# One 512-column product per tile and two additions on VectorE, in the value projection of a fused graph layer on Trainium2

## Chip, cores and metric

The kernel runs on one core of one Trainium2 chip. The metric is the device time of one execution in microseconds; lower is better. Times are medians of runs; the profile is of one execution.

## What is computed

For each of 8 batches of 1024 nodes with 256 features (x is 8 x 1024 x 256, float32):

```python
q = einsum('bnd,ed->bne', x, Wq);  k = einsum('bnd,ed->bne', x, Wk);  v = einsum('bnd,ed->bne', x, Wv)
rel = einsum('bnd,bmd->bnm', q, k)
rel = adjacency.T[None] * rel
rel = rel / norm(rel, axis=2, keepdims=True)
out = layernorm(x + einsum('bnm,bmd->bnd', rel, v), axis=-1)      # eps 1e-5
```

## The kernel before

The work is cut into 16 units, each half of the 1024 rows of one batch (512 rows, 4 tiles of 128). Every float32 operand of TensorE is split into a high and a low part of type fp32r, and a product A times B is computed as three matmuls, hi·hi, hi·lo and lo·hi, added up in PSUM.

In a unit u TensorE computes eight score tiles of 128 x 512 (`scores`, 6 matmuls of 512 columns each). VectorE multiplies each by the adjacency in place in PSUM (`mask`), ScalarE writes its high part (`split_rel`) and its square, VectorE writes the low part (`rel_split`), GpSimd adds up the squares (`add_square`), and TensorE multiplies the tile by x (`rel_x`, 6 matmuls) into two accumulating banks `zt`. `project_y` (twice per unit) prepares the left operand of the next unit's scores. Score and y tiles share four PSUM banks (`ring`).

The end of unit p = u-1 runs inside unit u: ScalarE and VectorE split `zt` into `zt_hi` and `zt_lo`; `norms` is one small matmul into the bank `fin[1]` that spreads the column sums of squares; VectorE copies the part of it that belongs to each partition (`keep_own`, line 848, which announces `own_kept`), reduces it (`norm_squares`), and GpSimd takes the power -1/2 (`rnorm`). TensorE's `finish(p, n)`, for each of the four row tiles n, multiplies z by Wv^T: 6 matmuls of 256 columns, with `zt_hi` or `zt_lo` as weights and the high part (`wv_hl[:, d, 0, :]`) or low part (`wv_hl[:, d, 1, :]`) of Wv^T streamed. VectorE's `add_x` adds rnorm times that to x in `xo`, and then computes mean and variance (`tile_stats`, `tile_aggr`, `variance`). GpSimd takes the inverse deviation (`inverse_deviation`, line 703). One unit later VectorE forms `shift_of` (line 892) and ScalarE normalises.

Before the change two row tiles share a `fin` bank (tiles 0 and 1 in `fin[0]`, 2 and 3 in `fin[1]`). `norms` writes `fin[1]`, so `finish` of tile 2 waits until `keep_own` has read it:

```python
if n == 2 and not at(w, LAST):
    pe.wait_ge(own_kept, w + 1)
```

All orders are written out by hand, one instruction stream per engine; waits hold everything behind them on the same engine. TensorE's order in a unit is scores 0, rel_x 6 and scores 1, rel_x 7 (of p), scores 2, project_y, scores 3, norms(p), rel_x 0, finish 0, finish 1, scores 4, rel_x 1, finish 2, finish 3, scores 5, rel_x 2, project_y, scores 6, rel_x 3, scores 7, rel_x 4, rel_x 5. VectorE reaches `keep_own` after mask 3 and, from the third unit on, after `shift_of(u - 2)`. Units alternate: even units split x for the next product on GpSimd in other places than odd units (in an odd unit `split_xt(u, k, 2)` follows `add_square(u, k, 2)`). The last unit has its own order (`last`), and its own projection uses the ring banks with the old form.

Of the kernel before, what the change touches and what calls it, by code (L numbers as in the profile page):

```python
# [40 lines left out]
def at(u, n):  # L41
    return isinstance(u, int) and u == n
# [41 lines left out]
def build(nc, x, xT, adj, wqk, wvT, out):  # L84
    ctx = ExitStack()
    with ctx:  # L86
# [92 lines left out]
        normsq_done = sem("normsq_done")  # L179
        rnorm_done = sem("rnorm_done")  # L180

        x_added = sem("x_added")
        stats_done = sem("stats_done")
        aggr_done = sem("aggr_done")
# [26 lines left out]
                return xo[i // 2][:, (i % 2) * 2:(i % 2 + 1) * 2, :]  # L211
            return raw[i // 2][:, (i % 2) * 2 * D:(i % 2 + 1) * 2 * D].rearrange("p (m d) -> p m d", m=2)

        def fin_of(w, n):
            if at(w, LAST):
                return ring[n][:, 0:D]
            return fin[n // 2][:, (n % 2) * D:(n % 2 + 1) * D]

        def zt_half(t, c):
            return t[:, :, c * D:(c + 1) * D]  # L220
# [79 lines left out]
        def _(pe):  # L300
# [112 lines left out]
            def finish(w, n):  # L413
                if at(w, LAST):
                    pe.wait_ge(zt_lo_done, w * KT + (n // 2 + 1))
                elif n == 0:
                    pe.wait_ge(zt_lo_done, w * KT + KT)
                    if at(w, 0):
                        pe.wait_ge(wv_hi_done, 1)
                        pe.wait_ge(wv_lo_done, 1)  # L420
                if n % 2 == 0 and not (at(w, 0) or at(w, LAST)):
                    pe.wait_ge(x_added, w * NT + (n + 2 - NT))
                if n == 2 and not at(w, LAST):
                    pe.wait_ge(own_kept, w + 1)
                n_ = slice(n * P, (n + 1) * P)
                o = fin_of(w, n)
                for d in range(KT):
                    mm(o, zt_hi[:, d, n_], wv_hl[:, d, 0, :], d == 0, False)
                    mm(o, zt_hi[:, d, n_], wv_hl[:, d, 1, :], False, False)
                    last = mm(o, zt_lo[:, d, n_], wv_hl[:, d, 0, :], False, d == KT - 1)  # L430
                last.then_inc(fin_full, 1)

            def first(u, k):
# [7 lines left out]
            def unit(u, k):  # L441
                p, kp = u - 1, (k - 1) % BODY
                w, kw = u + 1, (k + 1) % BODY
                scores(u, k, 0)
                rel_x(p, kp, 6)
                scores(u, k, 1)
                rel_x(p, kp, 7)
                scores(u, k, 2)
                project_y(w, kw, 0)
                scores(u, k, 3)  # L450
                norms(p)
                rel_x(u, k, 0)
                finish(p, 0)
                finish(p, 1)
                scores(u, k, 4)
                rel_x(u, k, 1)
                finish(p, 2)
                finish(p, 3)
                scores(u, k, 5)
                rel_x(u, k, 2)  # L460
                project_y(w, kw, 1)
                scores(u, k, 6)
                rel_x(u, k, 3)
                scores(u, k, 7)
                rel_x(u, k, 4)
                rel_x(u, k, 5)

            def last(u, k):
                p, kp = u - 1, (k - 1) % BODY
                scores(u, k, 0)  # L470
                rel_x(p, kp, 6)
                scores(u, k, 1)
                rel_x(p, kp, 7)
                scores(u, k, 2)
                scores(u, k, 3)
                scores(u, k, 4)
                norms(p)
                last_rel_x(0, 0)
                last_rel_x(0, 1)
                finish(p, 0)  # L480
                finish(p, 1)
                last_rel_x(1, 0)
                last_rel_x(1, 1)
                finish(p, 2)
                finish(p, 3)
                scores(u, k, 5)
                last_rel_x(2, 0)
                last_rel_x(2, 1)
                scores(u, k, 6)
                scores(u, k, 7)  # L490
                for m in range(3, MT):
                    last_rel_x(m, 0)
                last_rel_x(3, 1)
                last_rel_x(4, 1)
                norms(u)
                for m in range(5, MT):
                    last_rel_x(m, 1)
                for n in range(NT):
                    finish(u, n)
# [175 lines left out]
        def _(pool):  # L675
# [65 lines left out]
            def unit(u, k):  # L741
                odd = k % 2
                add_square(u, k, 1)
                if not odd:
                    split_xn(u, k, 1)
                add_square(u, k, 2)
                if odd:
                    split_xt(u, k, 2)
                inverse_norm(u - 1, (k - 1) % BODY)
                add_square(u, k, 3)  # L750
                if not odd:
                    split_xn(u, k, 2)
                add_square(u, k, 4)
                (split_xt if odd else split_xn)(u, k, 3)
                add_square(u, k, 5)
                if not odd:
                    split_xt(u, k, 0)
                add_square(u, k, 6)
                if odd:
                    split_xn(u, k, 0)  # L760
                else:
                    split_xt(u, k, 1)
                inverse_deviation(u - 1, (k - 1) % BODY, 0, NT, u)
                add_square(u, k, 7)

            def last(u, k):
                for j in (1, 2, 3):
                    add_square(u, k, j)
                inverse_norm(u - 1, (k - 1) % BODY)
                add_square(u, k, 4)  # L770
                inverse_deviation(u - 1, (k - 1) % BODY, 0, NT, u)
                for j in (5, 6, 7):
                    add_square(u, k, j)
                inverse_norm(u, k)
                pool.wait_ge(last_scaled, 1)
                pool.wait_ge(x_in[1], 16 * B)
                t = xo[k % 2][:, 1, :]
                nc.gpsimd.tensor_tensor(t, t, scaled, ALU.add).then_inc(last_added, 1)
                inverse_deviation(u, k, 0, 2, u + 1)
                inverse_deviation(u, k, 2, 4, u + 2)  # L780
# [6 lines left out]
        def _(dve):  # L787
# [67 lines left out]
                                        own_sum[:, :].rearrange("p (h t a) -> p t h a", h=2, t=NT),  # L855
                                        AX.XY, ALU.add).then_inc(normsq_done, 1)

            def add_x(w, kw, n):
                h = kw % 2

                dve.wait_ge(fin_full, w * NT + (n + 1 if at(w, LAST) else n // 2 * 2 + 2))
                if n == 0:
                    dve.wait_ge(rnorm_done, w + 1)
                    dve.wait_ge(x_in[h], w * 8 + (8 if h else 16))
                t = xo[h][:, n, :]
                nc.vector.scalar_tensor_tensor(t, fin_of(w, n), rnorm[h][:, n:n + 1], t,  # L866
                                               ALU.mult, ALU.add).then_inc(x_added, 1)

            def tile_stats(w, kw, n):
# [47 lines left out]
            def unit(u, k):  # L917
# [18 lines left out]
                keep_own(p)  # L936
                rel_split(u, k, 3)
                norm_squares(p)
                add_x(p, kp, 0)
                add_x(p, kp, 1)  # L940
                mask(u, k, 4)
                tile_stats(p, kp, 0)
                rel_split(u, k, 4)
                tile_stats(p, kp, 1)
                wait_stats(p, 0)
                add_x(p, kp, 2)
                tile_aggr(p, kp, 0)
                wait_stats(p, 1)
                add_x(p, kp, 3)
                tile_aggr(p, kp, 1)  # L950
                mask(u, k, 5)
                tile_stats(p, kp, 2)
                rel_split(u, k, 5)
                wait_stats(p, 2)
                tile_stats(p, kp, 3)
                tile_aggr(p, kp, 2)
                wait_stats(p, 3)
                y_split(w, kw, 1)
                tile_aggr(p, kp, 3)
                mask(u, k, 6)  # L960
                variance(p, kp, 0, NT)
                rel_split(u, k, 6)
                mask(u, k, 7)
                rel_split(u, k, 7)

            def last(u, k):
                p, kp = u - 1, (k - 1) % BODY
# [16 lines left out]
                keep_own(p)  # L984
                norm_squares(p)
                rel_split(u, k, 4)
                for n in (0, 2):
                    add_x(p, kp, n)
                    add_x(p, kp, n + 1)
                    tile_stats(p, kp, n)  # L990
                    tile_stats(p, kp, n + 1)
                    wait_stats(p, n + 1)
                    tile_aggr(p, kp, n)
                    tile_aggr(p, kp, n + 1)
                variance(p, kp, 0, NT)
                mask(u, k, 5)
                mask(u, k, 6)
                rel_split(u, k, 5)
                mask(u, k, 7)
                rel_split(u, k, 6)  # L1000
                shift_of(p, kp)
                rel_split(u, k, 7)

                column_sums(u, k)
                column_hi(u)
                column_lo(u)
                zt_split_half(0)
# [1 line left out]
                keep_own(u)  # L1009
                norm_squares(u)  # L1010
                zt_split_half(1)
                add_x(u, k, 0)
                tile_stats(u, k, 0)
                add_x(u, k, 2)
                tile_stats(u, k, 1)
                wait_stats(u, 1)
                tile_aggr(u, k, 0)
                tile_aggr(u, k, 1)
                variance(u, k, 0, 2)
                tile_stats(u, k, 2)  # L1020
                add_x(u, k, 3)
                tile_stats(u, k, 3)
                last_shift(0, 2)
                wait_stats(u, 3)
# [38 lines left out]
```

## Time and profile before

| | us |
|---|---|
| median of 3 runs | 459.61 (458.38 to 459.73) |
| profiled execution, its own time | 458.43 |
| span of its instructions | 456.7 |
| TensorE matmul busy | 448.6 (98%) |
| VectorE busy | 290.7 (64%) |
| ScalarE busy | 238.0 (52%) |
| GpSimd busy | 255.8 (56%) |
| granted TensorE clock, mean | 0.996 of 2.4 GHz |

The time around the span is 1.73 us. A matmul's duration in the rows includes its way through the array, and neighbouring matmuls overlap; what a matmul costs in a stream is the distance from its start to the next start. Weight loads (PEld) run beside the matmuls ahead of them.

### The profile page before, as it was taken

The numbers are of one execution on the slowest core, as the hardware profiler recorded it, in microseconds if no ns is written. First come the engines' busy times: TensorE is split into PE (matmuls) and PEld (weight loads), VectorE is DVE, ScalarE is ACT, GpSimd is POOL, SyncE is SP. The second block draws the span as 40 slices with busy tenths as digits, with TensorE's granted clock in tenths as the row PEclk, the third lists the DMA queues.
The fourth block names the chain that finished last, engine by engine and source line by source line (L and its number), as shares of the span: only waits on it lengthen the run. The fifth ranks groups of instructions, "written<-read, shape, count | busy, mean of one in ns | idle before, by whom it ended". The sixth has DMA issues, their size and how long they took to land.

```text
span 456.7 us, 7332 instructions
## 1 busy us (share of the span) xinstructions
PE 448.6 (98%) x2204; PEld 380.4 (83%) x2204; DVE 290.7 (64%) x634; ACT 238.0 (52%) x452; POOL 255.8 (56%) x222
## 2 busy tenths in 40 slices
PE   8999999999999999999999999999999999999994
PEld 7888888888888888888888888888888888888994
DVE  3656656666566666657666676566656676565874
ACT  4755365464554655555365454654556454554643
POOL 2593556735566555655637565574646735564542
PEclk9999999999999999999999999999999999999998
DMA  6910102304032031411213121131302313020022
GB/s 246 413 69 32 47 1 98 131 5 138 0 140 94 30 108 34 150 46 46 92 46 138 46 92 46 48 136 46 115 23 92 96 42 138 2 84 10 20 74 93
DMA packets 10963, 37.72 MB, mean 83 GB/s; under 512 B 1216, under 2 KB 1728, under 8 KB 10944
## 3 DMA queue, kind: packets, MB, share of 16 engines
q1 hardware_dynamic: 10800, 37.36, 23.4%
q8 instruction: 9, 0.15, 0.1%
q10 hardware_dynamic: 144, 0.13, 0.1%
q14 instruction: 10, 0.08, 0.1%
HBM read 29.10 MB, written 8.39 MB: 82 GB/s over the span
## 4 chain that ended last, share of the span: by engine, by line
PE 96%; DMA 1%; DVE 1%; issue 0%; ACT 0%; SPq 0%; POOLq 0%; POOL 0%
PE ring L303 48%; PE zt L303 39%; PE fin L303 9%; DMA raw<-xT 1%; SPq L249 0%; POOLq L86 0%; POOL rstd L703 0%; DVE xt_lo L789 0%; ACT xt_hi L509 0%; DVE g_lo L789 0%; ACT xo L662 0%; DVE xo L866 0%; DVE stats L876 0%; DVE meanvar L882 0%; DVE var_eps L886 0%
## 5 line engine op out<-in xcount | busy, mean ns | idle before, releaser
L711 POOL TENSOR_TENSOR sqsum<-sqsum,sq 128x512 f32<-128x512 f32 x112 | 145.4, 1298 | 146.2 <-ACT sq L566 145.9
L509 ACT ACTIVATE rel_hi<-ring 128x512 fp32r<-128x512 f32 x128 | 76.6, 599 | 200.5 <-DVE ring L806 200.2
L789 DVE TENSOR_TENSOR rel_lo<-ring,rel_hi 128x512 fp32r<-128x512 f32 x128 | 88.4, 691 | 105.7 <-ACT sq L566 101.8
L303 PE MATMUL zt<-rel_hi,xn_hi 128*128 128x512 f32 (+1 forms) x272 | 103.9, 382 | 0.0
L303 PE MATMUL zt<-rel_hi,xn_lo 128*128 128x512 f32 (+1 forms) x272 | 102.6, 377 | 0.0
L303 PE MATMUL zt<-rel_lo,xn_hi 128*128 128x512 f32 (+1 forms) x272 | 102.6, 377 | 0.0
L806 DVE TENSOR_TENSOR ring<-ring,adj_sb 128x512 f32<-128x512 f32 x128 | 88.2, 689 | 20.2 <-PE ring L303 19.4
L303 PE MATMUL ring<-y_hi,xt_hi 128*128 128x512 f32 x256 | 100.0, 391 | 0.0
L303 PE MATMUL ring<-y_lo,xt_hi 128*128 128x512 f32 x256 | 100.0, 390 | 0.0
L303 PE MATMUL ring<-y_hi,xt_lo 128*128 128x512 f32 x256 | 99.6, 389 | 0.0
L566 ACT ACTIVATE sq<-ring 128x512 f32<-128x512 f32 x112 | 66.6, 595 | 0.0
L303 PEld LDWEIGHTS zt<-rel_hi,xn_hi 128*128 128x128 f32 x272 | 51.2, 188 | 9.8
L303 PEld LDWEIGHTS zt<-rel_hi,xn_lo 128*128 128x128 f32 x272 | 51.2, 188 | 9.4
L303 PEld LDWEIGHTS zt<-rel_lo,xn_hi 128*128 128x128 f32 x272 | 51.2, 188 | 9.0
L303 PEld LDWEIGHTS ring<-y_hi,xt_lo 128*128 128x128 f32 x256 | 48.1, 188 | 10.2
L303 PEld LDWEIGHTS ring<-y_hi,xt_hi 128*128 128x128 f32 x256 | 48.2, 188 | 9.1
L303 PEld LDWEIGHTS ring<-y_lo,xt_hi 128*128 128x128 f32 x256 | 48.2, 188 | 8.9
L303 PE MATMUL fin<-wv_hl,zt_hi 128*128 128x256 f32 x240 | 44.1, 281 | 0.0
L303 PEld LDWEIGHTS fin<-wv_hl,zt_hi 128*128 128x128 f32 x240 | 39.1, 190 | 2.4
L866 DVE SCALAR_TENSOR_TENSOR xo<-fin,rnorm,xo 128x256 f32<-128x256 f32 x60 | 26.9, 470 | 18.8 <-POOL rnorm L698 12.1
L726 POOL TENSOR_TENSOR xn_lo<-raw,xn_hi 128x512 fp32r<-128x512 f32 x28 | 36.3, 1295 | 0.0
L718 POOL TENSOR_TENSOR xt_lo<-raw,xt_hi 128x512 fp32r<-128x512 f32 x28 | 36.2, 1294 | 0.0
(64 smaller groups left out, 482.6 us busy)
## 6 DMA issues: line engine op xcount, KB each, us to landing
raw<-xT SPq DMA_DIRECT2D x16, 512.0 KB, 3.4
xo<-x SPq DMA_DIRECT2D x16, 512.0 KB, 3.4
out<-xo SPq DMA_DIRECT2D x15, 512.0 KB, 2.6
raw<-x SPq DMA_DIRECT2D x14, 512.0 KB, 3.3
adj_sb<-adj SPq DMA_DIRECT2D x8, 512.0 KB, 7.7
wqk_sb<-wqk SPq DMA_DIRECT2D x2, 256.0 KB, 2.8
out<-xo SPq DMA_DIRECT2D x3, 128.0 KB, 1.9
wv_raw<-wvT SPq DMA_DIRECT2D x1, 256.0 KB, 7.4
```

The costliest lines, as they stand in the source:

```text
L303: return nc.tensor.matmul(o, l, r, start=start, stop=stop, skip_group_check=shared)
L509: return nc.scalar.activation(dst, src, ACT.Copy)
L566: nc.scalar.activation(dst[:, :], ring[s_bank(u, k, j)][:, :], ACT.Square).then_inc(squared, 1)
L711: nc.gpsimd.tensor_tensor(sqsum[h][:, :], sqsum[h][:, :], sq[(ADDS * h + j - 1) % 2][:, :], ALU.add).then_inc(added, 1)
L718: nc.gpsimd.tensor_tensor(xt_piece(xt_lo[nb], i), raw_xt(i), xt_piece(xt_hi[nb], i).bitcast(F32), ALU.subtract).then_inc(xt_lo_done, 1)
L726: nc.gpsimd.tensor_tensor(xn_piece(xn_lo, i), raw_xn(u, i), xn_piece(xn_hi, i).bitcast(F32), ALU.subtract).then_inc(xn_lo_done, 1)
L789: return nc.vector.tensor_tensor(dst, src, hi.bitcast(F32), ALU.subtract)
L806: nc.vector.tensor_tensor(t, t, adj_sb[:, j, (k % 2) * HALF:(k % 2 + 1) * HALF], ALU.mult).then_inc(masked, 1)
L866: nc.vector.scalar_tensor_tensor(t, fin_of(w, n), rnorm[h][:, n:n + 1], t, ALU.mult, ALU.add).then_inc(x_added, 1)
```

## The change

Each row tile gets a `fin` bank of its own, alternately `fin[0]` and `fin[1]`. The high part of z is multiplied once by both parts of Wv^T side by side (512 columns: the main half and the cross half of the bank), and the low part of z by the high part of Wv^T into the main half. So a tile has two matmuls of 512 columns and two of 256 instead of six of 256. VectorE adds the two halves to x one after the other (`add_main`, `add_cross`). `finish 1` now writes `fin[1]` and waits for `own_kept`; `finish 2` and `finish 3` wait until the cross half of tile 0 and of tile 1 has been added, and stand after scores 5 and scores 6. VectorE's order is spread anew from `norm_squares` to the end of the unit; GpSimd's `inverse_deviation` follows `add_square` 7 instead of preceding it. The last unit's own projection keeps its form.

```diff
-        def fin_of(w, n):
+        def fin_of(w, n, part=0):
             if at(w, LAST):
                 return ring[n][:, 0:D]
-            return fin[n // 2][:, (n % 2) * D:(n % 2 + 1) * D]
+            return fin[n % 2][:, part * D:(part + 1) * D]
...
-                if n % 2 == 0 and not (at(w, 0) or at(w, LAST)):
-                    pe.wait_ge(x_added, w * NT + (n + 2 - NT))
-                if n == 2 and not at(w, LAST):
+                if n == 1:
                     pe.wait_ge(own_kept, w + 1)
+                if n >= 2:
+                    pe.wait_ge(x_added, w * NT + (n - 1))
                 n_ = slice(n * P, (n + 1) * P)
-                o = fin_of(w, n)
+                w_ = [wv_hl[:, d, :, :].rearrange("p h e -> p (h e)") for d in range(KT)]
+                mm(fin[n % 2][:, :], zt_hi[:, 0, n_], w_[0], True, False)
                 for d in range(KT):
-                    mm(o, zt_hi[:, d, n_], wv_hl[:, d, 0, :], d == 0, False)
-                    mm(o, zt_hi[:, d, n_], wv_hl[:, d, 1, :], False, False)
-                    last = mm(o, zt_lo[:, d, n_], wv_hl[:, d, 0, :], False, d == KT - 1)
+                    mm(fin_of(w, n), zt_lo[:, d, n_], wv_hl[:, d, 0, :], False, False)
+                last = mm(fin[n % 2][:, :], zt_hi[:, 1, n_], w_[1], False, True)
                 last.then_inc(fin_full, 1)
...
                 finish(p, 1)
                 scores(u, k, 4)
                 rel_x(u, k, 1)
+                scores(u, k, 5)
                 finish(p, 2)
-                finish(p, 3)
-                scores(u, k, 5)
                 rel_x(u, k, 2)
                 project_y(w, kw, 1)
                 scores(u, k, 6)
+                finish(p, 3)
                 rel_x(u, k, 3)
...
+                add_square(u, k, 7)
                 inverse_deviation(u - 1, (k - 1) % BODY, 0, NT, u)
-                add_square(u, k, 7)
...
-            def add_x(w, kw, n):
+            def add_main(w, kw, n):
                 h = kw % 2
-                dve.wait_ge(fin_full, w * NT + (n + 1 if at(w, LAST) else n // 2 * 2 + 2))
+                dve.wait_ge(fin_full, w * NT + (n + 1))
...
+            def add_cross(w, kw, n):
+                h = kw % 2
+                dve.wait_ge(main_added, w * NT + (n + 1))
+                t = xo[h][:, n, :]
+                nc.vector.scalar_tensor_tensor(t, fin_of(w, n, 1), rnorm[h][:, n:n + 1], t,
                                                ALU.mult, ALU.add).then_inc(x_added, 1)
...
                 norm_squares(p)
-                add_x(p, kp, 0)
-                add_x(p, kp, 1)
+                add_main(p, kp, 0)
+                add_main(p, kp, 1)
+                add_cross(p, kp, 0)
+                add_cross(p, kp, 1)
                 mask(u, k, 4)
                 tile_stats(p, kp, 0)
                 rel_split(u, k, 4)
                 tile_stats(p, kp, 1)
+                mask(u, k, 5)
                 wait_stats(p, 0)
-                add_x(p, kp, 2)
+                add_main(p, kp, 2)
                 tile_aggr(p, kp, 0)
+                rel_split(u, k, 5)
+                add_cross(p, kp, 2)
                 wait_stats(p, 1)
-                add_x(p, kp, 3)
+                y_split(w, kw, 1)
...
```

## Rows read from the trace of the kernel before

**Rows 1.** The page: span, engine totals, granted clock by slices, chain that ended last.
```profile
span 456.7 us, 7332 instructions
...
PE 448.6 (98%) x2204; PEld 380.4 (83%) x2204; DVE 290.7 (64%) x634; ACT 238.0 (52%) x452; POOL 255.8 (56%) x222
...
PEclk9999999999999999999999999999999999999998
...
PE 96%; DMA 1%; DVE 1%; issue 0%; ACT 0%; SPq 0%; POOLq 0%; POOL 0%
```

**Rows 2.** Chain in time order (start us, us, what), one unit in the middle.
```profile
237.15 1.42 PE fin L303 x12
238.57 1.39 PE ring L303 x6
...
249.57 1.36 PE ring L303 x6
```

**Rows 3.** Groups by line and form: weight loads of the projection, additions on VectorE (busy us, mean ns).
```profile
L303 PEld LDWEIGHTS fin<-wv_hl,zt_hi 128*128 128x128 f32 x240 | 39.1, 190 | 2.4
...
L866 DVE SCALAR_TENSOR_TENSOR xo<-fin,rnorm,xo 128x256 f32<-128x256 f32 x60 | 26.9, 470 | 18.8 <-POOL rnorm L698 12.1 <-issue 6.0 <-PE fin L303 0.7
```

**Rows 4.** Tile view of `shift` (duration ns min/median/max, first and last start).
```profile
L892 DVE SCALAR_TENSOR_TENSOR shift<-meanvar,rstd x15: 149/152/815, 72.4 to 441.0; 128x4 f32<-128x4 f32 x15
```

**Rows 5.** Timeline (start us, us, engine, line, operation), TensorE: first projection products of four units.
```profile
44.25 0.39 PE L303 MATMUL fin<-wv_hl,zt_hi 128*128 128x256 f32 x2
...
236.99 0.39 PE L303 MATMUL fin<-wv_hl,zt_hi 128*128 128x256 f32 x2
...
264.52 0.39 PE L303 MATMUL fin<-wv_hl,zt_hi 128*128 128x256 f32 x2
...
429.75 0.40 PE L303 MATMUL fin<-wv_hl,zt_hi 128*128 128x256 f32 x2
```

**Rows 6.** Timeline, VectorE: own_sum copies and their neighbours in four units.
```profile
44.84 0.18 DVE L848 COPY_PREDICATED own_sum<-own_quad,fin 128x32 f32<-128x32 uint32 x1
...
237.64 0.18 DVE L848 COPY_PREDICATED own_sum<-own_quad,fin 128x32 f32<-128x32 uint32 x1
...
240.86 0.87 DVE L866 SCALAR_TENSOR_TENSOR xo<-fin,rnorm,xo 128x256 f32<-128x256 f32 x2 [1.19 <-issue]
...
253.60 0.69 DVE L789 TENSOR_TENSOR rel_lo<-ring,rel_hi 128x512 fp32r<-128x512 f32 x1 [1.22 <-ACT sq L566]
255.05 0.70 DVE L806 TENSOR_TENSOR ring<-ring,adj_sb 128x512 f32<-128x512 f32 x1 [0.76 <-PE ring L303]
...
265.11 0.81 DVE L892 SCALAR_TENSOR_TENSOR shift<-meanvar,rstd 128x4 f32<-128x4 f32 x1
265.85 0.18 DVE L848 COPY_PREDICATED own_sum<-own_quad,fin 128x32 f32<-128x32 uint32 x1
...
430.02 0.18 DVE L848 COPY_PREDICATED own_sum<-own_quad,fin 128x32 f32<-128x32 uint32 x1
```

**Rows 7.** Timeline, GpSimd: operations ahead of an even unit's shift and beside an odd one's.
```profile
235.82 1.30 POOL L711 TENSOR_TENSOR sqsum<-sqsum,sq 128x512 f32<-128x512 f32 x1 [0.56 <-ACT sq L566]
...
264.62 1.29 POOL L718 TENSOR_TENSOR xt_lo<-raw,xt_hi 128x512 fp32r<-128x512 f32 x1
```

**Rows 8.** Timeline near the end: TensorE held by a semaphore from VectorE.
```profile
447.76 0.40 PE L303 MATMUL ring<-wv_hl,zt_hi 128*128 128x256 f32 x2
447.87 0.69 DVE L789 TENSOR_TENSOR zt_lo<-zt,zt_hi 128x512 fp32r<-128x512 f32 x1 [2.46 <-ACT zt_hi L509]
...
448.12 0.40 PE L303 MATMUL ring<-wv_hl,zt_hi 128*128 128x256 f32 x2
...
448.61 0.30 PEld L303 LDWEIGHTS ring<-wv_hl,zt_hi 128*128 128x128 f32 x2 [0.18 <-DVE zt_lo L789]
448.61 0.50 PE L303 MATMUL ring<-wv_hl,zt_hi 128*128 128x256 f32 x2
...
449.07 0.40 PE L303 MATMUL ring<-wv_hl,zt_hi 128*128 128x256 f32 x2
```

More of the change, by code:

```diff
@@ L180, in build @@
         rnorm_done = sem("rnorm_done")
+        main_added = sem("main_added")
         x_added = sem("x_added")
@@ L415, in finish @@
                     pe.wait_ge(zt_lo_done, w * KT + (n // 2 + 1))
-                elif n == 0:
+                    n_ = slice(n * P, (n + 1) * P)
+                    o = fin_of(w, n)
+                    for d in range(KT):
+                        mm(o, zt_hi[:, d, n_], wv_hl[:, d, 0, :], d == 0, False)
+                        mm(o, zt_hi[:, d, n_], wv_hl[:, d, 1, :], False, False)
+                        last = mm(o, zt_lo[:, d, n_], wv_hl[:, d, 0, :], False, d == KT - 1)
+                    last.then_inc(fin_full, 1)
+                    return
+                if n == 0:
                     pe.wait_ge(zt_lo_done, w * KT + KT)
@@ L483, in last @@
                 last_rel_x(1, 1)
+                scores(u, k, 5)
                 finish(p, 2)
-                finish(p, 3)
-                scores(u, k, 5)
                 last_rel_x(2, 0)
@@ L489, in last @@
                 scores(u, k, 6)
+                finish(p, 3)
                 scores(u, k, 7)
@@ L769, in last @@
                 inverse_norm(u - 1, (k - 1) % BODY)
-                add_square(u, k, 4)
+                for j in (4, 5, 6, 7):
+                    add_square(u, k, j)
                 inverse_deviation(u - 1, (k - 1) % BODY, 0, NT, u)
-                for j in (5, 6, 7):
-                    add_square(u, k, j)
                 inverse_norm(u, k)
@@ L866, in add_x @@
                 nc.vector.scalar_tensor_tensor(t, fin_of(w, n), rnorm[h][:, n:n + 1], t,
+                                               ALU.mult, ALU.add).then_inc(x_added if at(w, LAST) else main_added, 1)
+            def add_cross(w, kw, n):
[3 more added lines that the diff above has]
+                nc.vector.scalar_tensor_tensor(t, fin_of(w, n, 1), rnorm[h][:, n:n + 1], t,
                                                ALU.mult, ALU.add).then_inc(x_added, 1)
@@ L944, in unit @@
                 tile_stats(p, kp, 1)
+                mask(u, k, 5)
                 wait_stats(p, 0)
-                add_x(p, kp, 2)
+                add_main(p, kp, 2)
                 tile_aggr(p, kp, 0)
+                rel_split(u, k, 5)
+                add_cross(p, kp, 2)
                 wait_stats(p, 1)
-                add_x(p, kp, 3)
+                y_split(w, kw, 1)
                 tile_aggr(p, kp, 1)
-                mask(u, k, 5)
+                mask(u, k, 6)
                 tile_stats(p, kp, 2)
-                rel_split(u, k, 5)
+                rel_split(u, k, 6)
+                add_main(p, kp, 3)
+                add_cross(p, kp, 3)
                 wait_stats(p, 2)
+                mask(u, k, 7)
+                tile_aggr(p, kp, 2)
                 tile_stats(p, kp, 3)
-                tile_aggr(p, kp, 2)
                 wait_stats(p, 3)
-                y_split(w, kw, 1)
+                rel_split(u, k, 7)
                 tile_aggr(p, kp, 3)
-                mask(u, k, 6)
                 variance(p, kp, 0, NT)
-                rel_split(u, k, 6)
-                mask(u, k, 7)
-                rel_split(u, k, 7)
             def last(u, k):
@@ L986, in last @@
                 rel_split(u, k, 4)
[L987 to L994, printed above, removed]
+                add_main(p, kp, 0)
+                add_main(p, kp, 1)
+                add_cross(p, kp, 0)
+                add_cross(p, kp, 1)
+                tile_stats(p, kp, 0)
+                tile_stats(p, kp, 1)
+                wait_stats(p, 1)
+                mask(u, k, 5)
+                tile_aggr(p, kp, 0)
+                tile_aggr(p, kp, 1)
+                add_main(p, kp, 2)
+                add_cross(p, kp, 2)
+                rel_split(u, k, 5)
+                mask(u, k, 6)
+                add_main(p, kp, 3)
+                add_cross(p, kp, 3)
+                tile_stats(p, kp, 2)
+                tile_stats(p, kp, 3)
+                wait_stats(p, 3)
+                mask(u, k, 7)
+                tile_aggr(p, kp, 2)
+                tile_aggr(p, kp, 3)
                 variance(p, kp, 0, NT)
[L996 to L999, printed above, removed]
                 rel_split(u, k, 6)
-                shift_of(p, kp)
                 rel_split(u, k, 7)
                 column_sums(u, k)
+                shift_of(p, kp)
                 column_hi(u)
@@ L1011, in last @@
                 zt_split_half(1)
-                add_x(u, k, 0)
+                add_main(u, k, 0)
                 tile_stats(u, k, 0)
-                add_x(u, k, 2)
+                add_main(u, k, 2)
                 tile_stats(u, k, 1)
@@ L1020, in last @@
                 tile_stats(u, k, 2)
-                add_x(u, k, 3)
+                add_main(u, k, 3)
                 tile_stats(u, k, 3)
```

## Prediction

> **What bounds the kernel now.** I read the page first: TensorE is busy 448.6 of 456.7 us, the clock is at the full 2.4 GHz level in nearly every slice, and the chain that ended last is TensorE for 96% [rows 1]. Then the chain in order of time: in the middle of the run one block of matmuls follows the other with no piece of another engine between them; a block of six 512-column matmuls takes 1.36 us and a pair of projection tiles (12 matmuls of 256 columns) 1.42 us [rows 2]. The unit's period is the distance between its first projection matmuls, 264.52 - 236.99 = 27.53 us [rows 5]. So a microsecond less on TensorE is a microsecond gained, and any new wait of TensorE is paid in full: there is no idle time there that could absorb it. VectorE's 64% leaves room, but a share of busy time doesn't say when a result is there; so I then read VectorE's timeline around the one place where TensorE is to wait earlier than before.
>
> **The product, part by part.** The columns streamed per tile don't change: 6 x 256 = 1536 before, 2 x 512 + 2 x 256 = 1536 after. What goes is two matmuls per tile, 8 per unit, 120 over the 15 units that have the new form. A 512-column matmul costs 1.36/6 = 227 ns from start to start, a 256-column one 1.42/12 = 118 ns [rows 2]. At 2.4 GHz the columns alone are 213 and 107 ns, so either has about 12 to 13 ns on top of its columns. New tile: 2 x 227 + 2 x 118 = 690 ns against 710; 20 ns x 60 tiles = 1.2 us. The block of scores behind a projection pair takes 1.39 instead of 1.36 us [rows 2]; with fewer short matmuls some of that 0.03 us, twice per unit, should go too (at most 0.9 us). Bounds: if a 256-column matmul is held up only by its neighbours and costs half of 227 ns, the new unit has 8 x 227 + 8 x 113 = 2.72 us against 2 x (1.42 + 0.03) = 2.90, 0.18 x 15 = 2.7 us; if the overhead goes with columns instead of instructions, only 8 x 5 ns x 15 = 0.6 us. I take 1.6 us, between the 1.2 and the 2.1 that it makes with the tails.
>
> The Trainium skill (TensorE: Matmul & The Clock Gate, "Wait — 56ns, not 53.3ns?") puts the fixed cost of a warm matmul at about 2.5 ns; by that price the 120 matmuls would be worth an estimated 0.3 us. The rows' 12 to 13 ns are of this kernel's own stream of load and matmul pairs, so the sum stays with them.
>
> **The wait on own_kept.** Before, only tile 2 waits for `own_kept`, 1.42 + 2 x 1.36 = 4.1 us after tile 0 [rows 2]. Now tile 1 does, 0.69 us after tile 0 starts, because it writes `fin[1]`, which `norms` filled. The path to `keep_own` isn't changed: it hangs on scores 1 to 3 of the same unit through mask, ScalarE and split, and TensorE's order up to tile 0 is the same too. So the distance from tile 0 to the end of `keep_own` can be read from the trace of before.
> - Even units (2 to 14, 7 of them): tile 0 starts at 236.99, so tile 1 would at 237.68 [rows 5]. `keep_own` runs from 237.64 to 237.82 [rows 6].
> - Odd units (3 to 13, 6 of them): tile 0 at 264.52, tile 1 due at 265.21 [rows 5]. Here the shift ahead of it, begun at 265.11, takes 0.81 us and `keep_own` ends only at 265.85 + 0.18 = 266.03 [rows 6]. The shift's duration is 0.15 us mostly and 0.81 at most [rows 4]; the timeline has the long value in these six units and the short one in the seven even ones. The long one ends, at 265.92, when GpSimd's subtraction ends, 264.62 + 1.29 = 265.91; in the even unit GpSimd's addition is over at 235.82 + 1.30 = 237.12 [rows 7], 0.5 us ahead of `keep_own`. Neither operation moves in the new order.
> - Unit 1 has no shift: tile 1 due at 44.94 [rows 5], `keep_own` ends at 45.02 [rows 6]. Unit 15: due at 429.75 + 0.69 = 430.44 [rows 5], `keep_own` ends at 430.20 [rows 6]: no stall.
>
> What a released wait costs beyond that is seen once near the end: VectorE ends at 447.87 + 0.69 = 448.56 and the held weight load starts at 448.61, 0.05 later; and the first three matmuls after it take 449.07 - 448.61 = 0.46 instead of 448.12 - 447.76 = 0.36 us, 0.10 more, as the load isn't hidden [rows 8]. So the loss is the end of `keep_own` + 0.05 - the due start + 0.10: 0.29 us in an even unit, 0.97 in an odd one, 0.23 in unit 1. Sum: 7 x 0.29 + 6 x 0.97 + 0.23 = 8.1 us. Bounds: with neither the 0.05 nor the 0.10 it is 7 x 0.14 + 6 x 0.82 + 0.08 = 6.0 us; with the load fully exposed (its mean is 0.19 us [rows 3]) instead of 0.10 it is 0.09 x 14 more, 9.4 us.
>
> The same page of the Trainium skill ("Step-by-step: what each phase is for") says that TensorE's queue pulls weight loads ahead of matmuls in flight; if the load went ahead of this wait too, an estimated 14 x 0.10 = 1.4 us of the loss would not be paid. In the row near the end the load itself waits for VectorE.
>
> **The rest of the edit.** VectorE gets 4 more additions per unit, from the same kind of operands at 470 ns [rows 3], about 0.4 us each in a row (a pair takes 0.87 [rows 6]): 1.6 us per unit, taken at nothing. Cover: tile 2 needs the cross half of tile 0. The additions start 240.86 - 236.99 = 3.87 us after tile 0 [rows 5, 6]; main, main, cross end 3 x 0.4 us later, at +5.1 to +5.2. Tile 2 stands after tile 0 (0.69), the stall (0.29), tile 1 (0.69) and three blocks (4.08), at +5.75, its load one 512-column matmul (0.23) ahead: 0.3 to 0.4 us of slack in even units, over 1 us in odd ones. Ring banks: the last split of a unit now ends some 0.65 us later (from 253.60 to about 254.25, as mask 7 now follows two additions), but mask 0 of the next unit waits for TensorE anyway, with 0.76 us idle ahead of it at 255.05 [rows 6], and the seventh product that needs this split comes three blocks after that. If this cover went, the price would be that of the third rival. `inverse_deviation` behind `add_square` 7 delays rstd by one addition of 1.3 us, and rstd is of no use until the shift in the middle of the next unit; the column sums, which need that addition, can start earlier. SP's queue is untouched. In the last unit the shift of unit 14 now stands between the column sums and their split, behind a later power on GpSimd; I allow 0.2 us (0 to 0.5).
>
> **Sum.** -1.6 + 8.1 + 0.2 = +6.7 us on the profiled execution's 458.43 (span 456.7 and 1.73 around it): 465.1. The three runs reach from 458.38 to 459.73 with median 459.61, the profiled one is near their lowest; I set the forecast a little above, at 465.5. Ends: -2.7 + 6.0 = +3.3 and -0.6 + 9.4 + 0.5 = +9.3, so 461.7 to 467.7 on the profiled run and up to 468.9 on the median.
>
> **Rivals.**
> - The wait is hidden, the change gains. Mechanism: `own_kept` comes ahead of tile 1's load. That decides where `keep_own` ends 0.4 us earlier against tile 0 in even units and 1.1 us in odd ones. For it: unit 15 has it so, and only VectorE's order in a few places is decisive. Against: every even and every odd unit shows the same distances, and nothing upstream of `keep_own` moves. It gives 458.43 - 1.6 = 456.8. Chance 0.10; about 0.06 of it is faster by over 0.3% and 0.04 within, as the gain is 0.6 to 2.7 us and 0.3% is 1.4 us, about what a measurement of this kernel can tell from no change.
> - The odd units lose their long shift. If GpSimd's square addition starts earlier or later against the shift, all 14 units stall like the even ones: 13 x 0.29 + 0.23 = 4.0 us, 458.43 - 1.6 + 4.0 = 460.8. For it: the overlap is only a matter of order, and GpSimd's end of unit is rearranged. Against: its square 2 waits for ScalarE in the same unit, not for the end of the last. Chance 0.12.
> - The additions come late as well: tile 2's cover of 0.3 to 0.4 us in the even units is lost, or VectorE with its 1.6 us more is late at the head of a unit. With some 0.5 us in each of 15 units: 465.1 + 7.5 = 472.6. Chance 0.09.
> - My forecast: slower by the stall at tile 1, 0.69.
>
> **How the numbers follow.** Faster 0.06, within 0.3% 0.04, slower 0.90. The range takes in the second rival at its low end and the forecast's own bounds at the high end, 460.5 to 469.2; the first and third rivals, 0.19, stay outside.
>
> **What would show it.** In the profile after: TensorE waits for own_sum (line of `keep_own`) in 14 units, about 0.2 us in even and 0.9 in odd ones; the projection has 240 matmuls fewer of 256 columns and 120 more of 512; the odd unit's period is near 28.4, the even one's near 27.7 us, the mean some 0.5 us above 27.53; the column sums start earlier; no wait of TensorE on the additions. I am wrong if tile 1 starts right behind tile 0, or if another wait of TensorE is as long as that on own_sum.

## The result and the profile after

| | before | after |
|---|---|---|
| median, us | 459.0 (457.52 to 459.73, 4 runs) | 467.85 (466.67 to 470.12, 4 runs) |
| profiled execution, own time / span, us | 458.43 / 456.7 | 467.53 / 465.8 |
| TensorE matmul busy, us | 448.6 | 452.5 |
| VectorE busy, us | 290.7 (64%) | 317.6 (68%) |

The ratio is 1.0186, 95% interval 1.0158 to 1.0214: the change costs 8.5 us by the ratio, 9.1 us by the spans. The forecast was 465.5 us, slower.

The page of the kernel after (span; busy time, share and instructions; granted clock by slices; chain that ended last):

```profile
span 465.8 us, 7124 instructions
...
PE 452.5 (97%) x2084; PEld 374.5 (80%) x2084; DVE 317.6 (68%) x694; ACT 238.5 (51%) x452; POOL 256.8 (55%) x222
...
PEclk9999999999999999999999999999999999999999
...
PE 41%; DVE 21%; issue 21%; ACT 10%; POOL 3%; DMA 1%; DVEq 1%; ACTq 1%; POOLq 0%; SPq 0%
```

The clock is at its full level as in [rows 1] (mean granted clock 0.999 of 2.4 GHz, 0.996 before), so nothing of this is TensorE running slower. TensorE's share of the chain has gone from 96% to 41%: the chain now runs through VectorE, ScalarE and gaps.

The waits of the kernel after (engine, its line, what it waited for: us in total, times, longest):

```profile
PEld fin L306 <- DVE own_sum L858: 10.1, 14, 1.2
DVE ring L816 <- PE ring L306: 9.8, 16, 1.4
...
PE fin L306 <- DVE own_sum L858: 5.3, 6, 0.9
```

TensorE is held 14 times by the copy into own_sum, the units in which the prediction put a stall. (PEld is the weight load, PE the matmul behind it: one stall, not two.) The `DVE ring` line is VectorE's idle time in front of the masks: 9.8 us. The same line of the waits of the kernel before:

```profile
DVE ring L806 <- PE ring L303: 19.4, 23, 1.6
```

The time for which VectorE sat early in front of a mask has halved; this turns out to matter.

The timeline of the kernel after, an even unit, the head of the next (odd) one and its projection (the `fin<-colsum_hl,fold` matmul is `norms`, once per unit):

```profile
240.17 0.18 PE L306 MATMUL fin<-colsum_hl,fold 128*128 128x32 f32 x1
...
241.68 0.39 PE L306 MATMUL fin<-wv_hl,zt_hi 128*128 128x512 f32 x1
...
242.34 0.19 DVE L858 COPY_PREDICATED own_sum<-own_quad,fin 128x32 f32<-128x32 uint32 x1
...
242.58 0.19 PEld L306 LDWEIGHTS fin<-wv_hl,zt_hi 128*128 128x128 f32 x1 [0.36 <-DVE own_sum L858]
...
243.39 0.40 PE L306 MATMUL ring<-y_hi,xt_hi 128*128 128x512 f32 x1
...
259.07 1.29 POOL L722 TENSOR_TENSOR sqsum<-sqsum,sq 128x512 f32<-128x512 f32 x1 [0.89 <-ACT sq L577]
...
259.57 0.39 PE L306 MATMUL ring<-y_hi,xt_lo 128*128 128x512 f32 x1
...
259.83 0.56 DVE L902 TENSOR_SCALAR var_eps<-meanvar 128x4 f32<-128x4 f32 x1
...
260.30 0.69 DVE L816 TENSOR_TENSOR ring<-ring,adj_sb 128x512 f32<-128x512 f32 x1
...
267.95 0.18 PE L306 MATMUL fin<-colsum_hl,fold 128*128 128x32 f32 x1
...
269.46 0.39 PE L306 MATMUL fin<-wv_hl,zt_hi 128*128 128x512 f32 x1
...
269.73 1.27 POOL L729 TENSOR_TENSOR xt_lo<-raw,xt_hi 128x512 fp32r<-128x512 f32 x1
...
270.22 0.80 DVE L908 SCALAR_TENSOR_TENSOR shift<-meanvar,rstd 128x4 f32<-128x4 f32 x1
...
270.94 0.18 DVE L858 COPY_PREDICATED own_sum<-own_quad,fin 128x32 f32<-128x32 uint32 x1
271.18 0.19 PEld L306 LDWEIGHTS fin<-wv_hl,zt_hi 128*128 128x128 f32 x1 [1.18 <-DVE own_sum L858]
...
271.99 0.40 PE L306 MATMUL ring<-y_hi,xt_hi 128*128 128x512 f32 x1
...
296.54 0.18 PE L306 MATMUL fin<-colsum_hl,fold 128*128 128x32 f32 x1
```

From one `norms` to the next the even unit takes 267.95 - 240.17 = 27.78 us and the odd one 296.54 - 267.95 = 28.59; before, every unit took 27.53 [rows 5].

- Even unit: tile 0 starts at 241.68, the copy ends at 242.34 + 0.19 = 242.53, the held load starts at 242.58, and scores 4 start at 243.39, 1.71 us after tile 0. Two tiles without a stall would take 2 x 0.69 = 1.38, so the stall is 0.33 us.
- Odd unit: tile 0 at 269.46; the shift is held until 270.22 + 0.80 = 271.02, when GpSimd's subtraction ends (269.73 + 1.27 = 271.00); the copy ends at 271.12, the load starts at 271.18, scores 4 at 271.99, 2.53 us after tile 0: a stall of 1.15 us.

The budget by such distances in all units: stalls 0.26 in unit 1, six times about 0.33 and once 0.40 in the even units, five times about 1.15 and once 1.22 in the odd ones, 9.6 us together. The stretches from the first `norms` to the fifteenth are 8.63 us longer in all, so some 1.0 us was gained on the rest of the unit; 0.23 us were lost in the last unit and 0.25 at the start, ahead of anything that changed: 8.63 + 0.23 + 0.25 = 9.1.

What the prediction missed stands in the same rows. The odd stall was to be 0.97 and is 1.15, because the copy ends 1.66 us after tile 0 instead of 1.51 [rows 5, 6]. VectorE is late at the head of the odd unit: scores 0 are done at 259.57 + 0.39 = 259.96, but mask 0 starts at 260.30 and doesn't wait for TensorE any more (before, it sat idle 0.76 us in front of it [rows 6]). Its last operation ahead of it, the addition of epsilon in `variance`, takes 0.56 us and ends with GpSimd's addition (259.07 + 1.29 = 260.36): the moved `inverse_deviation` has put `add_square` 7 beside it.

### The profile page after: what moved, and what is told of

Its sections match the earlier page's. It is cut to its first block, busy times and chain, and to the rows that moved or that the text cites. A ratio compares the mean times of both kernels' runs of the same rounds, so it can differ in the third digit from the quotient of the medians.

```text
span 465.8 us, 7124 instructions
## 1 busy us (share of the span) xinstructions
PE 452.5 (97%) x2084; PEld 374.5 (80%) x2084; DVE 317.6 (68%) x694; ACT 238.5 (51%) x452; POOL 256.8 (55%) x222
## 4 chain that ended last, share of the span: by engine, by line
PE 41%; DVE 21%; issue 21%; ACT 10%; POOL 3%; DMA 1%; DVEq 1%; ACTq 1%; POOLq 0%; SPq 0%
PE ring L306 20%; PE zt L306 17%; DVE ring L816 10%; ACT sq L577 7%; PE fin L306 4%; DVE rel_lo L799 2%; POOL sqsum L722 2%; DVE zt_lo L799 2%; DVE xo L875 2%; ACT sqsum L577 1%; ACT rel_hi L520 1%; DMA raw<-xT 1%; DVE xo L882 1%; DVE shift L908 1%; DVE stats L892 1%
## 5 line engine op out<-in xcount | busy, mean ns | idle before, releaser
L306 PEld LDWEIGHTS ring<-y_lo,xt_hi 128*128 128x128 f32 x256 | 48.1, 188 | 10.1
L306 PE MATMUL fin<-wv_hl,zt_hi 128*128 128x512 f32 x120 | 48.4, 405 | 5.7 <-DVE own_sum L858 5.3
L709 POOL TENSOR_TENSOR rnorm<-normsq,minus_half 128x4 f32<-128x4 f32 x16 | 16.3, 1019 | 29.8 <-DVE normsq L864 29.8
```

The lines of the kernel that those rows point to most:

```text
L306: return nc.tensor.matmul(o, l, r, start=start, stop=stop, skip_group_check=shared)
L709: nc.gpsimd.tensor_tensor(rnorm[kw % 2][:, :], normsq[:, :], minus_half[:, :], ALU.pow).then_inc(rnorm_done, 1)
```

## Experiments

All ratios are against the kernel before on the same chip.

**e3, the wait alone.** The kernel before with one line moved: tile 1 waits for the copy, six matmuls and one addition per tile as ever.

```diff
-                if n == 2 and not at(w, LAST):
+                if n == 1 and not at(w, LAST):
                     pe.wait_ge(own_kept, w + 1)
```

> The kernel before with one line changed: the wait for own_kept stands at tile 1 instead of tile 2. Nothing else of the change is in it: six products per tile, one addition per tile. Stall theory: by the distances in the trace of before, 0.27 us in seven even units, 0.95 in six odd ones, 0.21 in unit 1, 7.8 us in all: ratio 1.017. Rivals (additions, VectorE's order or the form of the product cost the time): no change, ratio 1.000.

Measured 467.49 us, ratio 1.0175 (1.0155 to 1.0195). Timeline of e3, the `norms` of an even unit, of the odd one after it and of the next even one:

```profile
242.10 0.18 PE L303 MATMUL fin<-colsum_hl,fold 128*128 128x32 f32 x1
...
269.91 0.18 PE L303 MATMUL fin<-colsum_hl,fold 128*128 128x32 f32 x1
...
298.37 0.18 PE L303 MATMUL fin<-colsum_hl,fold 128*128 128x32 f32 x1
```

27.81 us for the even and 28.46 for the odd unit, 0.28 and 0.93 above 27.53. By the ratio that is 8.0 us, where 7.8 were expected: the wait reproduces nearly the whole loss without anything else of the change.

**e1, the wait taken away.** In the changed kernel tile 1 stands one block later on TensorE, where the copy is long done.

```diff
                 finish(p, 0)
-                finish(p, 1)
                 scores(u, k, 4)
+                finish(p, 1)
                 rel_x(u, k, 1)
```

> The changed kernel with one move on TensorE: tile 1 of the projection stands behind scores 4, one block (1.36 us) later; everything else as changed. Stall theory (nearly all of the loss is TensorE held at tile 1 by the copy into own_sum): TensorE's waits on own_sum, 9.6 us in the profile after, go to zero, and the product's own gain of about 1.2 us shows: 457.5 to 459 us beside about 459 for the kernel before, ratio 0.995 to 1.000. Small waits of tile 2 on the additions are possible, up to 0.1 us in odd units. Rival (VectorE's four more additions and its new order are the loss): stays near 467, ratio about 1.018. Rival (the 512-column form itself costs more): the same, near 467.

Measured 465.12 us, ratio 1.0133 (1.0112 to 1.0154): neither of the two. The waits of e1:

```profile
PEld zt L306 <- issue: 5.7, 13, 0.6
...
PEld fin L306 <- DVE xo L882: 2.8, 10, 0.3
```

The waits on own_sum are gone. In their place TensorE's load of rel_x 0 (`zt`) is held 13 times (`issue`: this view names no releaser; the rows of e4 below show what it waits for); tile 2 is also held by the cross additions, 0.23 to 0.3 us, ten times. By the ratios only 0.0053 or 2.4 us came back. So the stall theory was incomplete: behind the stall stood another limit, almost as long.

**e4, tile 2 out of the additions' way too.** As e1, with tile 2 one more block later.

```diff
                 scores(u, k, 5)
-                finish(p, 2)
                 rel_x(u, k, 2)
+                finish(p, 2)
                 project_y(w, kw, 1)
```

> As e1, and tile 2 of the projection behind rel_x 2, one more block later, so that it doesn't come close to the additions it waits for. Stall theory: the same as e1 or up to 0.6 us faster (0.1 us in six odd units): ratio 0.994 to 0.999. If VectorE's additions are what bounds, no better than the changed kernel, 1.018.

Measured 464.92 us, ratio 1.0124 (1.0107 to 1.0140): again neither of the two. The timeline of e4, from the `norms` of one unit to that of the one after the next:

```profile
238.93 0.18 PE L306 MATMUL fin<-colsum_hl,fold 128*128 128x32 f32 x1
...
287.25 0.56 DVE L902 TENSOR_SCALAR var_eps<-meanvar 128x4 f32<-128x4 f32 x1
...
287.77 0.70 DVE L816 TENSOR_TENSOR ring<-ring,adj_sb 128x512 f32<-128x512 f32 x1
...
294.09 1.30 POOL L737 TENSOR_TENSOR xn_lo<-raw,xn_hi 128x512 fp32r<-128x512 f32 x1
...
294.59 0.68 DVE L799 TENSOR_TENSOR zt_lo<-zt,zt_hi 128x512 fp32r<-128x512 f32 x1
...
294.82 0.18 PE L306 MATMUL fin<-colsum_hl,fold 128*128 128x32 f32 x1
...
295.48 0.19 PEld L306 LDWEIGHTS zt<-rel_hi,xn_hi 128*128 128x128 f32 x1 [0.69 <-issue]
```

The two units take 55.89 us, 27.94 each. Mask 0 (287.77) starts with no wait behind the addition of epsilon. rel_x 0 may write `zt` only when both halves of the last unit's z are split: the second split ends at 294.59 + 0.68 = 295.27, and GpSimd's low part of x, needed in this unit too, at 294.09 + 1.30 = 295.39; the load starts at 295.48, where one behind `norms` (294.82) would have started at once. Both hang on mask 1 and 2 of the same unit, and so on a VectorE that is late from the head on. The new theory: VectorE's own loop with ScalarE (mask, two passes of ScalarE, split, eight times, with the additions and statistics between) has grown from less than 27.5 to 27.9 us by the four additions, and it is the bound as soon as the stall is gone. The held addition of epsilon lies in this loop too: it takes 0.56 us, where it takes 0.16 with no GpSimd operation beside it.

**e5, the additions left out.** e4 without `add_cross` for units 0 to 14; `add_main` releases the banks in its place. The product of the high part of z and the low part of Wv^T is computed and not added, so this kernel leaves a part of the result out.

```diff
-                add_cross(p, kp, 0)
-                add_cross(p, kp, 1)
...
-                add_cross(p, kp, 2)
...
-                add_cross(p, kp, 3)
```

> e4 (tiles 1 and 2 later on TensorE, no wait on own_sum left) without the four cross additions of VectorE for units 0 to 14: hi(z) times lo(Wv^T) is computed but not added to x, so that work is left out. Theory that a second limit stands behind the stall, VectorE's own loop, which the four additions (about 1.7 us per unit) have stretched from some 26.3 to 27.9 us per unit: the loop drops under TensorE's 27.4 us, mask 0 waits for TensorE again in most units, no wait ahead of rel_x 0: 457.5 to 458.5 us, ratio 0.996 to 0.999. Rival (the waits ahead of rel_x 0 come from the new order of tiles on TensorE or of the power on GpSimd): stays near 465, ratio 1.012.

Measured 458.37 us, ratio 0.9976 (0.9967 to 0.9985). VectorE's idle time in front of the masks, in e4:

```profile
DVE ring L816 <- PE ring L306: 7.6, 9, 1.4
```

and in e5, with the `norms` of e5:

```profile
DVE ring L816 <- PE ring L306: 20.8, 26, 1.4
...
236.49 0.18 PE L306 MATMUL fin<-colsum_hl,fold 128*128 128x32 f32 x1
...
263.95 0.18 PE L306 MATMUL fin<-colsum_hl,fold 128*128 128x32 f32 x1
```

TensorE has no wait left in the units and the period is 27.46 to 27.47 throughout. The order on TensorE and the moved power on GpSimd are as in e4, so without the additions there is no loss. That doesn't make them the whole of it: the addition of epsilon is still held in e5 (0.55 to 0.57 us in most units), but VectorE now has the time for it. Without the 0.40 us of the hold, e4's loop of 27.94 us would be an estimated 27.54, close to TensorE's 27.47. No run puts the power back in its old place with the additions kept, so how e4's loss divides between the additions and the hold is open.

**e6, all additions, in VectorE's gaps.** e4 with four of VectorE's operations behind a mask instead of behind a split, where it waits for ScalarE anyway.

```diff
                 add_cross(p, kp, 0)
-                add_cross(p, kp, 1)
                 mask(u, k, 4)
+                add_cross(p, kp, 1)
                 tile_stats(p, kp, 0)
...
-                rel_split(u, k, 5)
                 add_cross(p, kp, 2)
+                rel_split(u, k, 5)
...
                 mask(u, k, 6)
-                tile_stats(p, kp, 2)
-                rel_split(u, k, 6)
                 add_main(p, kp, 3)
+                tile_stats(p, kp, 2)
                 add_cross(p, kp, 3)
+                rel_split(u, k, 6)
```

> e4 with four operations of VectorE moved into gaps in which it waits for ScalarE (idle 0.83 to 0.90 us ahead of the splits of score tiles 4 to 7): cross 1 behind mask 4, cross 2 ahead of split 5, main 3 and cross 3 ahead of split 6. All work is done. VectorE-loop theory: about 1.6 us per unit goes under waits that are there anyway, the loop falls to about 26.3 us, TensorE is the bound again: ratio 0.996 to 0.999. Rival (VectorE's busy time as such, not its serial order with ScalarE, is what costs): as e4, 1.012.

Measured 458.46 us, ratio 0.9979 (0.9968 to 0.9990, 11 runs). Timeline of e6, two units:

```profile
235.88 0.18 PE L306 MATMUL fin<-colsum_hl,fold 128*128 128x32 f32 x1
...
263.35 0.18 PE L306 MATMUL fin<-colsum_hl,fold 128*128 128x32 f32 x1
...
281.51 0.57 DVE L902 TENSOR_SCALAR var_eps<-meanvar 128x4 f32<-128x4 f32 x1
...
282.85 0.70 DVE L816 TENSOR_TENSOR ring<-ring,adj_sb 128x512 f32<-128x512 f32 x1 [0.77 <-PE ring L306]
...
290.81 0.18 PE L306 MATMUL fin<-colsum_hl,fold 128*128 128x32 f32 x1
```

Period 27.47 and 27.46 us. Mask 0 is 0.77 us early again, as in [rows 6], though the addition of epsilon still takes its 0.57 us beside GpSimd. VectorE does the same work as in e4; only where it stands in the order differs. This version is faster than both the kernel before and the changed one.

**e7, VectorE in time, the stall kept.** The changed kernel with VectorE's order of e6, tile 1 where the change put it.

> The changed kernel with only VectorE's order of e6; tile 1 stands where the change put it and waits for own_kept. If VectorE is in time at the head of the units, the stall is that of the distances before: 0.29 us in even, 0.97 in odd units, 8.1 us in all, less the product's 1.2: ratio about 1.015. If the stall is hidden by VectorE's lateness alone, 1.000.

Measured 466.75 us, ratio 1.0163 (1.0149 to 1.0178). `norms` of e7:

```profile
239.80 0.18 PE L306 MATMUL fin<-colsum_hl,fold 128*128 128x32 f32 x1
...
267.58 0.18 PE L306 MATMUL fin<-colsum_hl,fold 128*128 128x32 f32 x1
...
296.03 0.18 PE L306 MATMUL fin<-colsum_hl,fold 128*128 128x32 f32 x1
```

27.78 and 28.45 us, 0.32 and 0.98 above e6's 27.465. With VectorE in time the odd stall is within 0.01 us of the predicted 0.97.

**e2 and e9, the copy ahead of the shift.** On VectorE, in the changed kernel (e2) and in e7 (e9):

```diff
+                wait_norm(p)
                 mask(u, k, 3)
-                wait_norm(p)
+                keep_own(p)
                 if not at(u, 1):
                     shift_of(u - 2, k)
-                keep_own(p)
                 rel_split(u, k, 3)
```

> The changed kernel with the copy into own_sum ahead of the shift on VectorE (the wait for norms stands ahead of mask 3, where norms is long done). Theory that the odd units' long stall is the shift held up behind GpSimd's subtraction: the copy ends 0.07 us earlier in even units and 0.72 earlier in odd ones, the stall falls from 0.33 to 0.26 and from 1.15 to about 0.43 us, 4.8 us in all: about 463 us, ratio about 1.008. Rival (GpSimd's operation holds VectorE as a whole, not the shift): the copy still ends when the subtraction ends, ratio stays 1.018.

e2: 464.99 us, ratio 1.0124 (1.0105 to 1.0144), not the 1.008 expected. The loads' waits on own_sum fell from 10.1 to 5.9 us, but the time stopped at that of e4, at VectorE's loop; by the time alone this settled nothing.

> e7 (the changed order on TensorE with its stall at tile 1, VectorE's loop short) with the copy into own_sum ahead of the shift. e2 couldn't show the copy's price in the time, since VectorE's loop of 27.9 us per unit took over there; here it is out of the way. Theory that the odd units' long stall is the shift held up behind GpSimd's subtraction: odd and even units stall alike, about 0.26 us, the odd period falls from 28.44 to about 27.75 and the even one from 27.79 to 27.72, some 4.5 us in all: ratio about 1.006 to 1.007. Rival (GpSimd holds up whatever VectorE does there): as e7, 1.016.

e9: 462.03 us, ratio 1.0061 (1.0045 to 1.0078), as expected. Timeline of e9:

```profile
237.57 0.18 PE L306 MATMUL fin<-colsum_hl,fold 128*128 128x32 f32 x1
...
265.29 0.18 PE L306 MATMUL fin<-colsum_hl,fold 128*128 128x32 f32 x1
...
266.90 1.30 POOL L729 TENSOR_TENSOR xt_lo<-raw,xt_hi 128x512 fp32r<-128x512 f32 x1
...
267.39 0.18 DVE L858 COPY_PREDICATED own_sum<-own_quad,fin 128x32 f32<-128x32 uint32 x1
267.48 0.73 DVE L908 SCALAR_TENSOR_TENSOR shift<-meanvar,rstd 128x4 f32<-128x4 f32 x1
...
293.00 0.18 PE L306 MATMUL fin<-colsum_hl,fold 128*128 128x32 f32 x1
```

Both kinds of unit now take 27.72 and 27.71 us. The copy runs at 267.39 for its 0.18 us in the middle of GpSimd's operation (266.90 to 268.20), while the shift behind it takes 0.73 and ends with it, at 268.21. So GpSimd holds up the shift, not VectorE as such, and the shift's place in front of the copy made the odd units' stall 0.7 us longer.

**e8, the form of the product alone.** e6 with each 512-column product cut into two of 256 columns into the same two halves of the bank.

```diff
-                mm(fin[n % 2][:, :], zt_hi[:, 0, n_], w_[0], True, False)
+                mm(fin_of(w, n), zt_hi[:, 0, n_], wv_hl[:, 0, 0, :], True, False, True)
+                mm(fin_of(w, n, 1), zt_hi[:, 0, n_], wv_hl[:, 0, 1, :], False, False, True)
...
-                last = mm(fin[n % 2][:, :], zt_hi[:, 1, n_], w_[1], False, True)
+                mm(fin_of(w, n), zt_hi[:, 1, n_], wv_hl[:, 1, 0, :], False, False, True)
+                last = mm(fin_of(w, n, 1), zt_hi[:, 1, n_], wv_hl[:, 1, 1, :], False, True, True)
```

> e6 with the 512-column products cut into two of 256 columns each, into the same halves of the same bank: all but the width of the product is as in e6, six matmuls per tile again. By 12 to 13 ns per matmul on top of its columns, 120 more matmuls cost 1.2 to 1.6 us against e6, and some 0.1 us per unit is seen in the unit's period. If the width makes no difference, the same as e6; with 2.5 ns per matmul (the Trainium skill, TensorE: Matmul & The Clock Gate, on the warm fixed cost) an estimated 0.3 us.

Measured 460.23 us, ratio 1.0023 (1.0014 to 1.0032), above e6 by 0.0044 or 2.0 us, a little more than the 1.2 to 1.6 expected. `norms` of e8:

```profile
236.09 0.18 PE L306 MATMUL fin<-colsum_hl,fold 128*128 128x32 f32 x1
...
263.67 0.18 PE L306 MATMUL fin<-colsum_hl,fold 128*128 128x32 f32 x1
```

27.58 us against 27.465: 0.115 us for 8 matmuls, 14 ns each, 1.7 us in 15 units. The wide product does gain what the rows said. But e8 has the old kernel's six matmuls per tile and is still 0.05 us per unit behind it. The distances between the starts in the two traces show where that is: the 24 matmuls of the projection take 2.84 us in e8 and 2.85 before, but the block of six behind each group of them takes 1.387 us instead of the 1.360 of other blocks, and e8 has four such groups per unit where the kernel before has two. Net, e6 gains 0.065 us per unit on the kernel before, about 0.9 us, near what its ratio says.

## Why the prediction came out as it did

- **The product, -1.6 us.** e8 against e6 measures 1.7 us for the form itself, 14 ns for each matmul saved, near the 12 to 13 ns read from the rows. By the Trainium skill's 2.5 ns for a warm matmul (TensorE: Matmul & The Clock Gate, "Wait — 56ns, not 53.3ns?") it would have been an estimated 0.3 us; the measured 1.7 us doesn't agree with that for this stream of loads and matmuls. The term left out that the tiles come to stand apart: in the changed kernel three groups per unit have a slower block behind them (about 1.38 us each), before it was two (1.39), with 1.36 elsewhere. So the 0.4 us taken for these blocks did not come, and about 1.0 us of the -1.6 arrived.
- **The wait on own_kept, +8.1 us.** The mechanism and its place were right: e3 has it alone, at 1.0175, and e7 has 0.32 and 0.98 us where 0.29 and 0.97 were forecast. In the changed kernel it is 9.6 us; the odd units are 0.18 us longer than forecast.
- **"The path to `keep_own` isn't changed", and the additions "taken at nothing".** This is the step that failed. The cover named for them was that mask 0 waits for TensorE with 0.76 us to spare. That idle time is the whole reserve of VectorE's loop: in units 2 to 14 of the kernel before, mask 0 is the only mask in front of which VectorE waits for TensorE (0.65 to 0.83 us). The four additions with the power's new place used it up: in the kernel after, 0.25 to 0.27 us are left at the head of most even units and nothing at the odd ones, mask 0 is 0.34 us late in odd units and the copy 0.15 later against tile 0, about 1 us over the six units. e7, with VectorE in time again, has the odd stall back at 0.98. What is worse, the same shortage is a bound of its own. The third rival had this mechanism (VectorE late at the head of a unit, 0.5 us per unit) and put it on top of the stall; it stands beside it, hidden as long as the stall is there. e4 against e6 gives its price: 0.0145 of 459.2, or 6.7 us, 0.48 us per unit in 27.94 against 27.47.
- **The held weight load.** In the changed kernel the load itself starts at 242.58, 0.05 us after the copy's end; it did not go ahead of the wait. It was due at 241.68 + 0.69 = 242.37, so 0.21 of the 0.33 us of the stall are its late start, and the other 0.12, where 0.10 were forecast, were paid as well.
- **The second rival, the odd units losing their long shift,** didn't happen by itself; e9 shows what it would have been worth.
- **The last unit, +0.2 us:** measured 0.23.

On the spans the sum, +6.7 us, is 2.4 us below the measured 9.1: 1.5 us in the wait (9.6 against 8.1, of which 1.2 in the odd units, where VectorE is late), 0.6 us in the product and 0.25 us at the start. The misses in the wait and the product lie on the same side. That it came this near is in part luck: the additions were not free, but the stall at tile 1 happened to be longer than the limit that they made, and covered it. As a guide to a repair the prediction would have misled: its first rival implies that a hidden wait gives 456.8 us, and e1, with the wait hidden, shows 465.

## What to carry to other kernels

A wait that moves to an earlier consumer is priced by two rows that are already in the trace of before: the end of the producer and the due start of the consumer, in every kind of unit, with what stands in front of the producer on its engine. When work is added to an engine that is not the bound, the reserve is not its idle share (VectorE was 64% busy) but, in this kernel, the idle time at the one place per round where it waits for the bounding engine; all other idle time belongs to its own loop with a third engine, and only work put into those very gaps is free. After taking a stall away, look for the limit behind it before crediting the whole stall: here 9.6 us of stall hid a second bound that left only 2.4 us to be had.

## What was not expected of the hardware

Two VectorE operations on 128 x 4 elements that read only SBUF are held until a running GpSimd operation ends: the shift takes 0.71 to 0.83 us in the odd units instead of 0.15, and the addition of epsilon 0.55 to 0.57 us in most units of the changed kernel instead of 0.16 with no GpSimd operation beside it. Each ends within 0.03 us of GpSimd's operation, while the copy into own_sum, which also reads PSUM, ran in 0.18 us beside one (e9).

The Trainium skill (SBUF — State Buffer, "Who interferes with whom") says that a VectorE instruction with two SBUF inputs contends with a GpSimd instruction that reads SBUF, that one in a two-port mode, which `tensor_scalar` can enter, contends with GpSimd too, and that the later of the two blocks fully. The trace agrees for the shift, which has two SBUF inputs (0.81 instead of 0.15 us). The addition of epsilon is a `tensor_scalar` and was held too (0.56 instead of 0.16 us), but no run shows in which mode it ran. The shift was seen ahead of the prediction, the addition of epsilon was not: moving a GpSimd operation changed which of VectorE's it blocks.
